# A gated cross-attention block: the second layer norm applied after its matmul, x2 transposed through HBM, and a new order of layers

### What does this kernel compute?

```python
Q = (layernorm(x) @ Wq.T + bq).reshape(bs, sl, H, HD)
K = (ctx @ Wk.T + bk).reshape(bs, sl, H, HD)
V = (ctx @ Wv.T + bv).reshape(bs, sl, H, HD)
score = einsum('bshd,bsgd->bshg', Q, K)
attn = einsum('bshg,bsgd->bshd', softmax(score), V).reshape(bs, sl, nf)
x2 = x + tanh(g_xattn[0]) * (attn @ Wo.T + bo)
w = weight * scale_weight[:, None]
y = x2 + tanh(g_ffn[0]) * (layernorm(x2) @ w.T + bias)
```

### What was edited?

- y = x2 + rstd * (x2 @ w') + shift * rowsum(w') + bias', with w' and bias' scaled by tanh(g_ffn) beforehand: F multiplies the raw x2, the residual of F scales by rstd, ScalarE makes the mean term, and GpSimd adds bias and mean term to x2 in two passes.
- x2 of chunks 0 to 4 is written to HBM, read back in blocks and transposed by VectorE; chunks 5 to 7 stay on TensorE. Of x1, chunks 0 and 1 stay on TensorE, and chunk 2 now goes through HBM too.
- A step is now score, K of the next chunk, V of the next, F of the chunk two back, Q of the next, attention, O of the last. PSUM banks are given out anew.
- The low parts of Wf and of the first attention output move to GpSimd. The order of a product's matmuls is now 8 with the high part of the left side, then 4 with its low part.

```diff
-FIRST_BOUNCED = 3
+FIRST_BOUNCED = 2
+LAST_BOUNCED = CHUNKS - 4
...
+            def save_x2(c, t):
+                sp.wait_ge(o_out, TILES * c + t + 1)
+                sp.sem_inc(sp_passed, 1)
+                sp.dma_start(x2_scratch[P * t:P * (t + 1), :], x2[:, t, :]).then_inc(x2_saved, DMA)
+
+            def load_x2_quads(c):
...
+                sp.wait_ge(x2_saved, DMA * TILES * (c + 1))
...
+                for q in range(QH):
+                    sp.dma_start(x2_quads[HD * q:HD * (q + 1)].rearrange("p (a x) -> p a x", x=P),
+                                 x2_scratch.rearrange("(a s) (q x) -> q s a x", s=HD, q=QH)[q]
+                                 ).then_inc(x2_moved, DMA)
...
-                terms = [(k, a, b) for a, b in ((HI, HI), (LO, HI), (HI, LO)) for k in range(KC)]
+                terms = [(k, HI, b) for k in range(KC) for b in (HI, LO)] + [(k, LO, HI) for k in range(KC)]
...
 (TensorE, the steps)
-                k_layer(i + 1)
-                o_layer(i - 1)
-                q_layer(i + 1)
-                attend(i)
...
-                turn_x2(i - 1)
-                v_layer(i + 1)
-                f_layer(i - 1)
...
+                k_layer(i + 1, "o", i - 2)
+                v_layer(i + 1, "q", i)
+                if isinstance(i, int) and i == 2:
+                    sum_rows()
+                f_layer(i - 2, "k", i + 1)
+                q_layer(i + 1, "v", i + 1)
                 attend(i)
...
+                o_layer(i - 1, "f", i - 2)
...
 (TensorE, last chunk's step)
+                o_layer(i - 1, "q", i)
+                for t in range(TILES):
+                    turn_x2(i - 2, t)
+                f_layer(i - 2, "o", i - 2)
                 attend(i)
+                for t in range(TILES):
+                    turn_x2(i - 1, t)
+                f_layer(i - 1, "o", i - 1)
+                return o_layer(i, "f", i - 2)
...
+            def last_tensor_step():
+
+                turn_x2(CHUNKS - 1, 0)
+                f_layer(CHUNKS - 1, "f", CHUNKS - 2, (0,), lambda: turn_x2(CHUNKS - 1, 1))
+                f_layer(CHUNKS - 1, "f", CHUNKS - 2, (1,))
...
 (ScalarE)
-            def x2_apply(c, t):
...
+            def mean_terms(c):
...
+                    nc.scalar.activation(mean_term[:, t, :], scale_row[:], ACT.Identity,
+                                         scale=own_row(1, c)[1][:, t:t + 1]).then_inc(terms_made, 1)
...
 (VectorE)
+            def x2_turn(c):
+
+                dve.wait_ge(x2_moved, DMA * QH * (c + 1))
+                nc.vector.transpose(x2_t.rearrange("p k (a s) -> p a k s", s=HD),
+                                    x2_quads.rearrange("p (a r k) -> p a k r", k=KC, r=HD)
+                                    ).then_inc(x2_turned, TILES)
...
-                    nc.vector.scalar_tensor_tensor(x2_of(c)[:, t, cols], out_bank[:, cols], tanh_g[:, 1:2],
-                                                   x2_of(c)[:, t, cols], ALU.mult, ALU.add).then_inc(f_out, 1)
+                    nc.vector.scalar_tensor_tensor(
+                        x2_of(c)[:, t, cols], out_bank if out_bank.shape[1] < D else out_bank[:, cols],
+                        own_row(1, c)[0][:, t:t + 1], x2_of(c)[:, t, cols], ALU.mult, ALU.add).then_inc(f_out, 1)
...
 (VectorE, a step)
                 scores_turn(i)
                 softmax_a(i)
-                x1_turn(i + 1)
+                k_turn(i + 1, 0)
                 softmax_b(i)
-                k_turn(i + 1, 0)
+                x2_turn(i - 2)
                 k_turn(i + 1, 1)
+                x1_low(i + 1)
+                x2_low(i - 2)
+                v_bias(i + 1, 0)
+                attn_low(i - 1, 0)
+                v_bias(i + 1, 1)
+                attn_low(i - 1, 1)
+                f_residual(i - 2, 0)
                 spread_first(i)
...
 (GpSimd)
             def x2_bias(c):
...
                     nc.gpsimd.tensor_tensor(x2_of(c)[:, t, :], x2_of(c)[:, t, :], bf_row[:], ALU.add
+                                            ).then_inc(x2_gated, 1)
+                for t in range(TILES):
...
+                    pool.wait_ge(terms_made, TILES * c + t + 1)
+                    nc.gpsimd.tensor_tensor(x2_of(c)[:, t, :], x2_of(c)[:, t, :], mean_term[:, t, :], ALU.add
                                             ).then_inc(x2_biased, 1)
```

More of the change, by code:

```diff
@@ L137, in gated_attention_kernel @@
         attn_ps = psum("attn_ps", 2)
-        last_tile = tuple((acc[TILES + n], slice(D // 2 * n, D // 2 * (n + 1))) for n in range(2))
+        last_tile = tuple((attn_ps[:, BANK * n:BANK * n + D // 2], slice(D // 2 * n, D // 2 * (n + 1)))
+                          for n in range(2))
         biases_in, bk_made, bv_in, consts_in = sem("biases_in"), sem("bk_made"), sem("bv_in"), sem("consts_in")
@@ L235, in steps @@
         def steps(engine, step, ahead=2):
-            step(0)
-            step(1)
-            with engine.Fori(2, CHUNKS - ahead) as i:
+            for i in range(3):
+                step(i)
+            with engine.Fori(3, CHUNKS - ahead) as i:
                 step(i)
@@ L254, in final, with shared_copy, x2_by_pe, low_pair @@
             return isinstance(c, int) and c == CHUNKS - 1
-        def late_f(c):
-            return isinstance(c, int) and c == CHUNKS - 3
+        def shared_copy(c):
+            return isinstance(c, int) and c == CHUNKS - 2
         def by_pe(c):
             return isinstance(c, int) and c < FIRST_BOUNCED
-        def second(c):
-            return isinstance(c, int) and c == 2
-        def bank(layer, c, t):
[L269 to L278, removed]
+        def x2_by_pe(c):
+            return isinstance(c, int) and c > LAST_BOUNCED
+        def low_pair(layer, c):
+            if not isinstance(c, int):
+                return layer in ("k", "f", "o")
+            return (layer, c) in {
+                ("k", 0), ("k", 1), ("v", 1), ("v", 2), ("o", 0),
+                ("f", CHUNKS - 3), ("o", CHUNKS - 1),
+            } or layer == "k" and c > 2 or layer == "f" and c < CHUNKS - 3 or layer == "o" and c < CHUNKS - 2
+        def bank(layer, c, t):
+            if layer == "v" and first(c):
+                return attn_ps[:, BANK * t:BANK * (t + 1)]
+            return acc[t if low_pair(layer, c) else TILES + t][:]
         def x1_bank(c, t):
-            return (score_ps[t][:], attn_ps[:, BANK * t:BANK * (t + 1)], acc[TILES + t][:])[c]
-        def x2_bank(c, t):
-            return acc[t][:] if late_f(c) else score_ps[t][:]
+            return (score_ps[t][:], attn_ps[:, BANK * t:BANK * (t + 1)])[c]
         def by_k(turned):
@@ L294, in x2_source @@
         def x2_source(c):
-            return lambda t: by_k(x2_bank(c, t))
-        def at_parts(c):
-            return x2_parts if first(c) else xa_parts
+            if x2_by_pe(c):
+                return lambda t: by_k(score_ps[t][:])
+            return lambda t: x2_t[:, :, P * t:P * (t + 1)]
         def x1_parts(c):
-            return xa_parts if isinstance(c, int) and c < FIRST_BOUNCED else x2_parts
+            return xa_parts if by_pe(c) else spare_parts
         def ctx_of(c):
@@ L427, in _ @@
                 sp.dma_start(row[:], dram.partition_broadcast(P)).then_inc(consts_in, DMA)
[L428 to L431, removed]
             def sync_step(i):
[L434 to L445, removed]
+                if exists(i - 2) and not x2_by_pe(i - 2):
+                    load_x2_quads(i - 2)
+                if exists(i - 1):
+                    load_res(i - 1)
                 if exists(i + 2):
@@ L453, in sync_step @@
                     save_v(i + 1)
-                if exists(i - 1) and not late_f(i - 1):
-                    save_y(i - 1)
+                if exists(i - 2):
+                    save_y(i - 2)
+                if exists(i + 3):
+                    load_ctx(i + 3)
                 if exists(i + 1):
                     load_v(i + 1)
+                if exists(i - 1) and not x2_by_pe(i - 1):
+                    save_x2(i - 1, 0)
+                    save_x2(i - 1, 1)
             steps(sp, sync_step, ahead=3)
+            save_y(CHUNKS - 1)
             sp.wait_ge(v_saved, V_SAVED * CHUNKS)
+            sp.wait_ge(x2_saved, DMA * TILES * (LAST_BOUNCED + 1))
             for t in range(TILES):
@@ L526, in turn_x1, with turn_x2, k_layer @@
                     turn(x_norm, x1_bank(c, t), x1_turned, t)
[L528 to L552, removed]
+            def turn_x2(c, t):
+                pe.wait_ge(o_out, TILES * c + t + 1)
+                if c == CHUNKS - 3:
+                    pe.wait_ge(s_turned, 2 * CHUNKS - 1 + t)
+                else:
+                    pe.wait_ge(x2_lo, TILES * (c - 1) + t + 1)
+                features = x2_of(c)[:, t, :].rearrange("p (n k) -> p k n", k=KC)
+                for k in range(KC):
+                    last = pe.transpose(score_ps[t][:, P * k:P * (k + 1)], features[:, k], ident[:])
+                last.then_inc(x2_turned, 1)
+            def k_layer(c, prev, prev_c):
```

(126 more changed lines are left out.)

380 lines of the change are left out of this document (164 added, 216 removed).

### Where does the old version spend its time?

How to read it: one execution, slowest core, us unless ns; L and a number is a source line. 1 busy time by engine, 2 the same in 40 slices (tenths; PEclk the granted TensorE clock), 3 DMA queues, 4 the chain that set the end, 5 groups by cost and what they waited for, 6 DMA issues and landing times.

```text
span 272.0 us, 7917 instructions
## 1 busy us (share of the span) xinstructions
PE 261.9 (96%) x3124; PEld 213.7 (79%) x3124; DVE 218.3 (80%) x360; ACT 154.0 (57%) x351; POOL 102.6 (38%) x113
## 2 busy tenths in 40 slices
PE   6999998999999899999999999999999999989995
PEld 6778886888888688887888788887888878767775
DVE  2697998899829983899929996599948997798983
ACT  4566968844882559334890548625493357448310
POOL 3028721321680257321652237402573214413731
DMA  6999880440496048342474245550453420241313
GB/s 202 387 304 354 163 219 4 120 116 8 166 309 143 1 157 264 124 77 76 161 233 113 34 153 174 174 116 0 154 189 120 82 77 2 80 80 37 119 40 116
DMA packets 57830, 37.03 MB, mean 136 GB/s; under 512 B 35920, under 2 KB 45392, under 8 KB 57808
## 3 DMA queue, kind: packets, MB, share of 16 engines
q1 hardware_dynamic: 57808, 36.73, 45.6%
HBM read 25.71 MB, written 11.01 MB: 135 GB/s over the span
## 4 chain that ended last, share of the span: by engine, by line
PE 78%; DVE 11%; ACT 3%; issue 3%; DMA 2%; SPq 1%; DVEq 0%; ACTq 0%
PE acc L480 64%; PE attn_ps L640 4%; PE score_ps L614 4%; PE score_ps L518 2%; DMA late<-wv_t 2%; PE acc L508 2%; ACT late L823 2%; DVE turned L1079 1%; DVE stats L978 1%; DVE wv_parts L959 1%; DVE late L1148 1%; DVE k_t L1039 1%; DVE spread L1126 1%; SPq L396 1%; PE acc L518 1%
## 5 line engine op out<-in xcount | busy, mean ns | idle before, releaser
L480 PE MATMUL acc<-wf_parts,x_parts 128*128 128x512 f32 (+1 forms) x204 | 45.9, 379 | 0.2 <-DVE late L1155 0.2
L1328 POOL TENSOR_TENSOR rstd<-var_eps,minus_half 128x2 f32<-128x2 f32 (+1 forms) x19 | 15.1, 797 | 78.9 <-DVE var_eps L989 78.9
L480 PEld LDWEIGHTS acc<-wf_parts,x_parts 128*128 128x128 f32 x204 | 36.5, 188 | 7.6 <-ACT x_parts L721 0.6
L823 ACT ACTIVATE late<-attn_ps 32x256 f32<-32x256 f32 x108 | 40.5, 375 | 3.1 <-PE attn_ps L640 0.7
L480 PE MATMUL acc<-wo_parts,xa_parts 128*128 128x512 f32 x168 | 40.4, 392 | 0.2 <-DVE xa_parts L959 0.2
L480 PEld LDWEIGHTS acc<-wo_parts,xa_parts 128*128 128x128 f32 x168 | 31.2, 188 | 7.6 <-DVE xa_parts L959 1.1
L480 PE MATMUL acc<-wv_parts,ctx_parts 128*128 128x512 f32 x144 | 34.9, 396 | 0.0
L480 PE MATMUL acc<-wk_parts,ctx_parts 128*128 128x512 f32 x144 | 34.7, 395 | 0.0
L795 ACT ACTIVATE k_keys<-k_t,bk_keys 128x64 f32<-128x64 f32 x112 | 27.6, 341 | 12.3 <-DVE k_t L1039 12.0
L480 PEld LDWEIGHTS acc<-wk_parts,ctx_parts 128*128 128x128 f32 x144 | 26.5, 188 | 5.9
L480 PEld LDWEIGHTS acc<-wv_parts,ctx_parts 128*128 128x128 f32 x144 | 26.4, 188 | 5.4
(11 more groups left out here) (120 smaller groups left out, 447.2 us busy)
## 6 DMA issues: line engine op xcount, KB each, us to landing
x_norm<-x SPq DMA_DIRECT2D x8, 512.0 KB, 5.5
v_scratch<-v_or_norm SPq DMA_DIRECT2D x8, 512.0 KB, 3.5
v_keys<-v_scratch SPq DMA_DIRECT2D x16, 256.0 KB, 4.0
x_res<-x SPq DMA_DIRECT2D x8, 512.0 KB, 3.8
ctx_raw<-ctx_t SPq DMA_DIRECT2D x7, 512.0 KB, 4.8
out<-late SPq DMA_DIRECT2D x13, 256.0 KB, 2.0
x_scratch<-raw_spare SPq DMA_DIRECT2D x5, 512.0 KB, 3.0
raw_spare<-x_scratch SPq DMA_DIRECT2D x20, 128.0 KB, 2.8
```

Of the source, the lines that this page charges most:

```text
L480: last = pe.matmul(dst, left(a, k), right(b, k), start=(n == 0), stop=(n == len(terms) - 1))
L823: nc.scalar.activation(attn_rows(g, q), attn_block(g, q), ACT.Identity).then_inc(a_out, 1)
L1328: nc.gpsimd.tensor_tensor(rstd[which][:, t], var_eps[which][:, t], minus_half[:, t], ALU.pow).then_inc(n_rstd[which], count)
```

### What were the times without the change?

| | before |
|---|---|
| time, median of 3 | 274.39 us (274.19 to 274.55) |
| span of the profiled execution | 272.0 us |
| TensorE busy | 261.9 us, 96% |
| VectorE busy | 218.3 us, 80% |
| ScalarE busy | 154.0 us, 57% |
| GpSimd busy | 102.6 us, 38% |
| granted TensorE clock | 1.000 |
| 24 matmuls of one layer and chunk | 5.60 us |
| residual after O (L1163), after F (L1155), mean of one tile | 741 ns, 712 ns |
| low part of one tile of x1 or x2 (L959), mean | 685 ns |
| VectorE transpose of one chunk of x1 (L1001), mean | 1235 ns |

### What was predicted before the run?

TensorE was taken to set the pace, busy for all 30.00 us of the stretch read. The sum was 274.4 - 5.8 - 1.2 + 3.6, or 271.0; fewer waits might give 1 us more: 270.0 us, range 266.5 to 273.8.

### Faster or slower?

Run time went up by 7.8%.

The changed kernel takes 296.65 us, median of 4 (295.20 to 297.69), beside 274.47 us for the kernel before: the ratio is 1.078, with a 95% interval of 1.073 to 1.084. It is 22.2 us slower; 270.0 us had been forecast, with a range up to 273.8 us. The profiled execution took 297.69 us, its span is 296.0 us.

A forecast was written before the change was run, and what follows sets the result against it.

The forecast's parts named there:

- Both VectorE and GpSimd stay below TensorE by the busy times: In a step: VectorE gets about 1.2 us for the new turn, GpSimd 2.55 us for the mean term, both below TensorE.
- The turns taken from TensorE are worth 5.8 us, about 1 us a step: On TensorE: six transposes removed, x2 of five chunks and x1 of one, worth 5.1 to 6.5 us, say 5.8.
- The turn of x2 adds 1.2 us to VectorE: In each step, VectorE gets about 1.2 us for the new transpose of x2.
- K and V hide the trip of x2 through HBM: In each step, x2's trip through HBM has K and V, about 12.8 us with score, to hide behind.
- The new order saves 1.2 us at the last attention: At the last softmax, O, a turn and all of F fill TensorE's 1.16 us wait for VectorE's spread: 1.2 us saved.
- The end loses 3.6 us: 0.8 behind the last O by GpSimd's four additions, 2.8 ahead of it by the part of an F that moved there: At the end: GpSimd's longer chain ends 0.8 us later after O, and 2.8 us of moved F are not hidden.
- Waits in the first steps may give 1 us more: Fewer waits for low halves and in the first steps may save 1 us more, taking 271.0 to 270.0 us.
- The strongest way to slower: VectorE stands behind x2's trip, GpSimd's passes stretch its SBUF work: five steps 1 us longer, 278 us; slower overall 0.14.

### Why was the prediction wrong?

The main cause of the 22 us is that GpSimd's additions hold up VectorE's instructions that read two tensors from SBUF, and that the change puts more of these additions, and at another time, beside VectorE's way from the score to x2's parts. With GpSimd's two passes over x2 left out for five of the eight chunks the changed kernel took 287.7 us in place of 296.65; without them for all chunks 285.8; without the residual's bias too 278.6 us. Those three additions, left out, are 18.1 us. Not all of that is VectorE held up: at the end the last residuals need GpSimd's sums and waited 3.91 us for them, and without the passes the end was 3.6 us shorter. Nor are the additions all the change's own: the kernel before has one of the passes and the residual's bias, in all about 41 us of GpSimd. In the step read there they stood beside VectorE work that reads PSUM, and cost VectorE little: a pass of 2.55 us ran beside two low parts of x2, read from PSUM, that took 1.29 us for both. Taken out, they show where the time goes, not how fast a whole version would be.

The rest is in part open. With GpSimd's work at the start put back as well, the kernel took 274.5 us, about as much as before the change and not the 270.0 forecast. Its steps of chunks 2 to 6 were 6.0 us shorter than before, but it lost 4.9 us up to the score of chunk 2 and 2.0 behind the last score (one F counted in the stretch it moved to). One cause at the start is known, a wait of 3.07 us behind two low parts that took 4.72 us beside GpSimd. The new order of the layers was in every run, and what it costs there is not shown.

The Trainium skill says in "SBUF — State Buffer", section "Summary: rules for kernel authors", that when a VectorE instruction has two SBUF inputs while the GpSimd one reads SBUF, the second of them to issue "fully blocks" until the first finishes. The traces agree: in the last softmax two additions of GpSimd ran from 254.11 to 256.80 us, and the two subtractions issued beside them at 254.20 us ended at 257.09, 0.3 us behind, after 2.89 us in place of 0.75. The trace of the kernel before had such a meeting already: a low part of the attention output took 2.58 us beside GpSimd's low part of ctx, and 0.68 us with GpSimd idle.

- *Both VectorE and GpSimd stay below TensorE by the busy times.* This is the step that failed. It added 1.2 us for the turn to VectorE and 2.55 us for the mean term to GpSimd, as if their times were independent, and so put no wait of TensorE into the steps. VectorE went from 25.9 to 30.2 us in the step of chunk 4. The same work of it, where GpSimd's additions were left out, took 25.5 us. The sum of busy times was below the step's length even then; what it missed is the order: x2's high and low parts came 1.07 and 0.96 us late, and TensorE waited inside each step.
- *The turns taken from TensorE are worth 5.8 us, about 1 us a step.* Right in mechanism and size: without the additions the steps took 30.6 us where the kernel before took 31.85. In the changed kernel the gain was more than eaten, with 33.2 us a step.
- *The turn of x2 adds 1.2 us to VectorE.* Mis-sized: it reads with a step of four elements and took 1.97 us, where x1's, in runs of adjacent elements, takes 1.23. It is not the cause: with this turn left out the time stayed at 297.2 us, since the low parts behind it then met GpSimd's additions sooner.
- *K and V hide the trip of x2 through HBM.* Right for chunks 1 to 4, where no turn of x2 shows a wait for its DMA. For chunk 0 it waited 1.35 us, F 3.31 us, and 8 of F's matmuls then ran at a granted clock of 0.50: that step lost 5.8 us. With the additions left out and the start of before, that step fell to 31.5 us, and F had no wait. Moving the low part of Wf alone back to VectorE changed nothing (38.4 us), because it met other work of GpSimd.
- *The new order saves 1.2 us at the last attention.* The wait is gone, but O of the chunk before now waits 2.4 us and then runs at a clock of 0.52, since its low part stands behind a subtraction held up by the residual's bias. Without the additions it waits 0.3 us.
- *The end loses 3.6 us: 0.8 behind the last O by GpSimd's four additions, 2.8 ahead of it by the part of an F that moved there.* Behind O this was right: the last residual was forecast 10.4 us behind O; O ended at 282.4 and its last two halves began at 292.67 us, 10.2 later, and from the end of O to the end of the kernel it is 13.6 us, where it was 12.7. Ahead of O the term was mis-sized: from the last score to the end of that O it is 33.5 us, where it was 26.0, so 7.6 us were lost, and the end as a whole lost 8.5. With the three additions left out the same way took 30.1 us.
- *Waits in the first steps may give 1 us more.* The wrong way: up to the score of chunk 2, 4.4 us were lost, 2.78 of them in the first attention. Wf was scaled by GpSimd beside the first softmax, and the two subtractions took 3.58 us where two took 0.75. With the old start that wait went, but another took its place, so the whole of these 4.4 us is not settled.
- *The strongest way to slower.* The sentence named the mechanism, GpSimd's added passes that stretch VectorE's SBUF work, at 1 us in each of five steps. In the changed kernel the steps of chunks 3 to 5 took 1.4 us more each, chunk 2's 5.8 and chunk 6's 1.2. It left out that the same holds for the residual's bias, the start and the end, and that behind the waits of 2.4 and 3.3 us the clock was low too.

### What carries over to other kernels?

VectorE and GpSimd are not two independent budgets: before work is given to GpSimd, or its place in the step changes, look at what VectorE does at that moment, and count each VectorE instruction with two SBUF inputs as waiting for the GpSimd one that has begun. The same addition is nearly free beside VectorE work that reads PSUM or has one input, and here two of them cost VectorE 1.5 to 2.1 us beside the softmax. A mean of one tile's instructions that rises from one kernel to the next, with the shape unchanged, is the row that shows it.

### What was not expected of the hardware?

- A 128x1024 transpose of 32x32 blocks on VectorE took 1232 ns where its source has adjacent elements, and 1968 to 1990 ns, in all five, where it reads every fourth element.
- After waits of 3.31 and 2.41 us TensorE came back at a granted clock of 0.50 and 0.52, the level of 1.2 GHz: 8 matmuls took 3.78 us, and 4 took 2.04. It is not so every time: behind the wait of 2.78 us at the first attention the clock was 1.00, and behind the same wait, 2.81 us, with the three additions left out it was 0.57. With the slow matmuls behind it (3.78 us in place of 1.87, and 4.89 for the next 16 in place of 3.94) the wait of 3.31 us in the step of chunk 2 cost about twice as much.
- GpSimd loses time too: its residual bias went from a mean of 1335 to 1500 ns, its low part of ctx from 2425 to 2749 ns.
